# Slot lists in place of scattered tokens, and two matrix products in other stages

## The edit

- Routing no longer scatters the normalized rows. They are stored in token order to a table `xtab` (whose row 0 is zero). For each batch of tiles TensorE builds a list, place by place, of the token that stands there: a product of a one-hot of the place's row in a tile of 128 places with a one-hot of its column, weighted by the token's number plus one. The experts gather their rows by that list, 8 indirect DMAs of 128 rows for each of 8 experts, and their results go out over the sync queue. The zero fill of the old buffer is gone.
- The W0 product goes from the relations stage to the first gather stage, where it is added in PSUM to the transposed sums. The transposed, normalized x is stored to DRAM for that and loaded again.
- The product with the second layer's W goes from the combine stage (before the gather) to the second gather stage (after the sums). The combine stage stores normalized rows scaled by `dinv`, and writes each tile's own row, transposed, into `accT` in place of the zeros that the second gather stage started from.

```diff
@@ stage_relations
                     def store(t, u):
+                        rest(k, sp, S["xt"], t + 2)
+                        sp.dma_start(k.xnt[bass.ds(t * P, P)], xnT[:, u].rearrange("p k t -> p (k t)")).then_inc(s_n[u], 16)
...
-                        for a in range(2):
-                            hold(k, act, S["b"], t + 1)
-                            ins = act.activation(k.accT[:, a, bass.ds(t * P, P)], psb[:, a * P:(a + 1) * P],
-                                                 ACT.Identity, bias=k.biasT[:, a:a + 1])
...
-                        for a in range(2):
-                            for kk in range(2):
-                                mm = pe.matmul(psb[:, a * P:(a + 1) * P], w0[:, kk, a * P:(a + 1) * P], xnT[:, u, kk],
-                                               start=(kk == 0), stop=(kk == 1))
@@ stage_first
-                            pool.indirect_dma_start(
-                                k.buf, bass.IndirectOffsetOnAxis(ap=k.slot_write[:, t:t + 1].bitcast(U32), axis=0),
-                                xn[:, t % XN], None).then_inc(s_s[t % SR], 16)
...
+                        sp.dma_start(xw[:, t % XR].rearrange("p k t -> p (k t)"), k.xnt[t * P:(t + 1) * P]).then_inc(s_x[t % XR], 16)
...
+                                sp.dma_start(k.xtab[1 + t * P:1 + (t + 1) * P], xn[:, t % XN]).then_inc(s_s[t % SR], 16)
...
                         for kk in range(2):
-                            mm = pe.transpose(psa[:, kk * P:(kk + 1) * P], k.accT[:, kk, t * P:(t + 1) * P], k.ident[:])
+                            pe.matmul(psa[:, kk * P:(kk + 1) * P], k.accT[:, kk, t * P:(t + 1) * P], k.ident[:],
+                                      start=(kk == 0), stop=(kk == 1), is_transpose=True, skip_group_check=True)
+                        for kk in range(2):
+                            mm = pe.matmul(psa[:, 0:D], xw[:, t % XR, kk], k.w0[:, kk], start=False, stop=(kk == 1),
+                                           skip_group_check=True)
...
+                    def lists(b):
+                        n = batches[b][1] - batches[b][0]
+                        pe.wait_ge(S["rt"], ROUTE * (b + 1))
+                        for i in range(n):
+                            mm = pe.matmul(psc[:, P:P + EX * TB], at_row[:, i], at_col[:, i], start=(i == 0), stop=(i == n - 1))
+                        mm.then_inc(S["li"], 1)
...
+                        v.tensor_tensor(xb[:, t % XR], xb[:, t % XR], bias[:], ALU.add).then_inc(S["xw"], 1)
...
+                        link(v.tensor_tensor(full[:, 0:n], over_e(val, n), over_t(steps, n), ALU.is_ge))
...
+                        link(v.tensor_tensor(at_row[:, 0:n], along_free(P, n), over_n(row, n, P), ALU.is_equal))
+                        link(v.tensor_tensor(at_col[:, 0:n], along_free(EX * TB, n), over_n(col, n, EX * TB), ALU.is_equal))
+                        link(v.tensor_tensor(at_col[:, 0:n], at_col[:, 0:n], over_n(idk, n, EX * TB), ALU.mult))
@@ stage_experts
-                    sp.dma_start(xr[:, u], rows(e)).then_inc(s_x[u], 16)
...
+                        pool.indirect_dma_start(
+                            xr[:, e % 2, n], None, k.xtab,
+                            bass.IndirectOffsetOnAxis(ap=k.slot_token[:, e * TB + n:e * TB + n + 1].bitcast(U32), axis=0)
+                        ).then_inc(s_g[e % 2][n], 16)
...
+                for n in range(TB):
+                    at = (EX - 1) * CS + n * P
+                    sp.wait_ge(S["yc"], TB * (EX - 1) + n + 1)
+                    sp.dma_start(k.ybuf[at:at + P], ys[:, n]).then_inc(S["sc"], 16)
@@ stage_combine
-                    act.copy(xnT[:, t % 2], halves(pst[:, t % 2, 0:2 * P])).then_inc(S["xt"], 1)
-
-                def table(t):
...
+                    act.activation(xs[:, t % XR], xo[:, t % XR], ACT.Identity, bias=rstd[:, t % 2, 3:4],
+                                   scale=rstd[:, t % 2, 2:3]).then_inc(S["xn"], 1)
+
+                def own(t):
+                    act.wait_ge(S["tp"], t + 1)
+                    act.copy(tile(t), halves(pst[:, t % 2, 0:2 * P])).then_inc(S["own"], 1)
...
-                        mm = pe.matmul(psm[:, t % 2, 0:D], xnT[:, t % 2, kk], w[:, kk], start=(kk == 0), stop=(kk == 1))
@@ stage_second
-                            mm = pe.transpose(psa[:, t % 2, kk * P:(kk + 1) * P], k.accT[:, kk, t * P:(t + 1) * P], k.ident[:])
+                            mm = pe.matmul(psa[:, t % 2, 0:D], k.accT[:, kk, t * P:(t + 1) * P], wg[:, kk],
+                                           start=(kk == 0), stop=(kk == 1))
```

More of the change, by code:

```diff
@@ L135, in _, with stage_edges @@
                                     base=0, pattern=[[1, P]], channel_multiplier=-1))
-def stage_edges(k, x, src, dst, etype, W_r, W0_w, W0_b):
+def stage_edges(k, x, src, dst, etype, W_r, W0_w):
     nc, NG = k.nc, k.NG
@@ L239, in _ @@
                 act.dma_start(w0raw[:], W0_w.rearrange("(a p) i -> p a i", p=P)).then_inc(s_w0, 16)
-                with nc.allow_non_contiguous_dma("one bias of each column"):
-                    act.dma_start(k.biasT[:], W0_b.rearrange("(a p) -> p a", p=P)).then_inc(s_w0, 16)
                 for u in range(4):
@@ L588, in _ @@
                         deg.wait_sp(sp)
+                    sp.wait_ge(s_n[0], 16 * (NR // 2 + 2))
+                    sp.wait_ge(s_n[1], 16 * (NR // 2 + 1))
                     sp.wait_ge(s_h[0], 32 * (NR // 2 + 1) + 16)
@@ L593, in _ @@
                 def _(pool):
+                    pool.memset(k.accT[:], 0.0).then_inc(S["z"], 1)
                     pool.wait_ge(S["xn"], 1)
[L595 to L601, removed]
                     pool.dma_start(k.ybuf[k.EX * k.CS:], k.zpad[:, 0:k.D]).then_inc(s_f[0], 16)
-                    pool.wait_ge(s_f[0], 16 * 5)
-                    pool.wait_ge(s_f[1], 16 * 4)
+                    pool.dma_start(k.xtab[0:1], k.zpad[0:1]).then_inc(s_f[1], 16)
+                    pool.wait_ge(S["z"], 1)
+                    pool.wait_ge(s_f[0], 16)
+                    pool.wait_ge(s_f[1], 16)
                 @block.vector
@@ L767, in stage_first @@
     nm = ("tok", "ld", "x0", "x1", "x2", "x3", "tp", "a", "st", "var", "std", "rec", "nm", "xn", "t2", "xt", "lg",
-          "rt", "ex", "pe", "sl")
+          "rt", "ex", "pe", "sl", "xw", "li", "la")
     S = {n: k.sem("g_" + n) for n in nm}
     s_x = [S[f"x{u}"] for u in range(XR)]
-    s_s = [k.pool_dma_sem(f"g_s{u}") for u in range(SR)]
+    s_s = [k.sem(f"g_s{u}") for u in range(SR)]
+    TB = k.CS // P
     with ExitStack() as st:
@@ L910, in _ @@
                     pool.memset(xn[:, :, D:k.DB], 0.0).then_inc(S["tok"], 1)
-                    pool.iota(tok_i[:], pattern=[[P, NT]], base=EX * k.CS, channel_multiplier=1).then_inc(S["tok"], 1)
+                    pool.iota(tok_i[:], pattern=[[P, NT]], base=1, channel_multiplier=1).then_inc(S["tok"], 1)
                     pool.wait_ge(S["tok"], 2)
                     pool.tensor_copy(tok[:], tok_i[:]).then_inc(S["tok"], 1)
[L915 to L921, removed]
-                            pool.indirect_dma_start(
-                                k.buf, bass.IndirectOffsetOnAxis(ap=k.slot_write[:, t:t + 1].bitcast(U32), axis=0),
-                                xn[:, t % XN], None).then_inc(s_s[t % SR], 16)
                     for g in slots:
@@ L972, in _ @@
                                 load(t + XR)
+                        for b in ended(g - 10):
+                            sp.wait_ge(S["sl"], b + 1)
+                            for t in range(*batches[b]):
+                                sp.wait_ge(S["xn"], t + 1)
+                                sp.dma_start(k.xtab[1 + t * P:1 + (t + 1) * P], xn[:, t % XN]).then_inc(s_s[t % SR], 16)
+                    for u in range(SR):
+                        sp.wait_ge(s_s[u], 16 * len(range(u, NT, SR)))
                 @block.tensor
@@ L1044, in _ @@
                             logits(t)
+                        for b in ended(g - 8):
+                            lists(b)
                         for b in ended(g - 6):
@@ L1218, in _ @@
                             build(g + 1)
+                        for b in ended(g - 9):
+                            fold(b)
                         for b in ended(g - 7):
@@ L1239, in stage_experts @@
     FB, TB = F // P, CS // P
[L1240 to L1243, removed]
+    nm = ("b", "bt", "bc", "w0", "w1", "v0", "v1", "c0", "c1", "tp", "tc", "h", "hc", "y", "yt", "yg", "yc", "sc", "n", "m", "z")
+    S = {n: k.sem("x_" + n) for n in nm}
+    s_w, s_v, s_c = ((S[a + "0"], S[a + "1"]) for a in ("w", "v", "c"))
+    s_g = [[k.pool_dma_sem(f"x_g{u}{n}") for n in range(TB)] for u in range(2)]
     halves = [(a, min(a + 512, k.CAP)) for a in range(0, k.CAP, 512)]
@@ L1265, in weights @@
             queue.dma_start(b2s[:, u], b2[e:e + 1].rearrange("o d -> (o d)").partition_broadcast(P)).then_inc(s_c[u], 16)
-        rows = lambda e: k.buf[e * CS:(e + 1) * CS].rearrange("(a p) d -> p a d", p=P)
```

(78 more changed lines are left out.)

192 lines of the change are left out of this document (92 added, 100 removed).

## The computation

```python
# layer 1: relational graph layer on xn = layernorm(x)
h_all = einsum('nd,rdo->rno', xn, W_r)                       # 16 products per row
msg = h_all[edge_type, src] / deg[edge_type, dst][:, None]
x = x + segment_sum(msg, dst) + xn @ W0_w.T + W0_b
# layer 2: mixture of 8 experts on xn = layernorm(x), each with C = 977 places
idx = argmax(softmax(xn @ gate_w + gate_b)); prb = the largest probability
pos = rank of the token among those of its expert; kept = pos < C
buf[idx, pos] = xn                                           # dropped where not kept
ybuf = relu(buf @ w1 + b1) @ w2 + b2                         # per expert
x = x + nan_to_num(ybuf[idx, min(pos, C - 1)] * (prb * kept))
# layer 3: graph layer on xn = layernorm(x), dinv = 1 / sqrt(in-degree + 1)
h = xn @ W
x = x + leaky_relu(segment_sum(dinv[src] * dinv[dst] * h[src], dst, with self loops) + b)
# layer 4: one LSTM layer over the rows, and a mix of its outputs
```

## The kernel as it stood

| what | us |
|---|---|
| median of 3 runs (lowest, highest) | 4293.77 (4289.6, 4295.48) |
| the profiled execution | 4290.27 |
| its span, first to last instruction | 4287.7 |
| TensorE busy in the span (matmul) | 3575.4 |
| VectorE, GpSimd, ScalarE busy | 1847.8, 1636.3, 900.6 |

### Its profile

One profiled execution on the slowest core, in us unless ns is written; L12 is line 12 of the kernel. 1 busy time (PEld: TensorE's weight loads), 2 busy tenths in 40 slices (PEclk: granted clock), 3 DMA queues, 4 the chain that ended last, 5 costly groups with the idle time before them and its releaser, 6 DMA issues. The chain is left out here.

```text
span 4287.7 us, 61539 instructions
## 1 busy us (share of the span) xinstructions
PE 3575.4 (83%) x19781; PEld 2791.4 (65%) x19781; DVE 1847.8 (43%) x5651; ACT 900.6 (21%) x2499; POOL 1636.3 (38%) x1757
## 2 busy tenths in 40 slices
PE   6999999888887787769999655667677779999996
PEld 3555444477777677756666545555555559999996
DVE  4445400134444444542333642233445554444687
ACT  2333333200000011112222310000000003444453
POOL 1000000177777777750000357777777750000000
PEclk9999999977777887769999887887888899999998
DMA  5333343333444444432221443444455554433333
GB/s 218 135 127 135 119 171 150 134 112 113 114 116 117 118 118 121 120 94 91 82 82 51 141 154 104 121 133 137 150 159 172 171 173 147 154 109 114 108 108 108
DMA packets 213143, 546.88 MB, mean 128 GB/s; under 512 B 42849, under 2 KB 111310, under 8 KB 197975
## 3 DMA queue, kind: packets, MB, share of 16 engines
q1 hardware_dynamic: 125448, 301.92, 20.8%
q0 software_dynamic: 83344, 235.84, 18.9%
q10 hardware_dynamic: 4032, 5.24, 0.4%
HBM read 363.45 MB, written 178.97 MB: 127 GB/s over the span
## 5 line engine op out<-in xcount | busy, mean ns | idle before, releaser
L1672 POOL DMA_INDIRECT b_msg<-scratch_gtab,k_src_row x784 | 762.2, 972 | 267.9 <-issue 260.9
L932 POOL DMA_INDIRECT a_msg<-scratch_hrel,k_rel_row x784 | 751.5, 959 | 240.8 <-issue 236.5
L1721 PE MATMUL b_ps<-b_hit,b_msg 128*128 128x128 f32 x3136 | 497.4, 325 | 299.1 <-DMA b_msg<-scratch_gtab,k_src_row 290.6
L996 PE MATMUL a_ps<-a_hit,a_msg 128*128 128x128 f32 x3136 | 558.0, 351 | 195.3 <-DMA a_msg<-scratch_hrel,k_rel_row 186.9
L1721 PEld LDWEIGHTS b_ps<-b_hit,b_msg 128*128 128x128 f32 x3136 | 465.4, 235 | 362.3 <-issue 277.6
L713 PE MATMUL r_psm<-k_w,r_xnT 128*128 128x512 f32 x1568 | 693.7, 596 | 3.3 <-ACT r_hst L671 2.4
L996 PEld LDWEIGHTS a_ps<-a_hit,a_msg 128*128 128x128 f32 x3136 | 518.0, 258 | 227.6 <-DVE a_hit L1102 114.7
L2099 PE MATMUL l_psg<-k_hall,k_whhT 128*128 128x128 f32 x4672 | 566.2, 279 | 5.6 <-DVE k_hall L2216 5.4
L2099 PEld LDWEIGHTS l_psg<-k_hall,k_whhT 128*128 128x128 f32 x4672 | 543.6, 193 | 13.3 <-DVE k_hall L2216 5.9
L713 PEld LDWEIGHTS r_psm<-k_w,r_xnT 128*128 128x128 f32 x1568 | 292.0, 191 | 334.7 <-issue 331.5
L671 ACT COPY r_hst<-r_psm 128x512 f32<-128x512 f32 x392 | 229.4, 586 | 417.3 <-PE r_psm L713 417.3
(11 more groups left out here) (267 smaller groups left out, 3698.3 us busy)
## 6 DMA issues: line engine op xcount, KB each, us to landing
scratch_hrel<-r_hst SPq DMA_DIRECT2D x98, 1024.0 KB
l_xr<-scratch_xrow SPq DMA_DIRECT2D x146, 512.0 KB, 3.6
scratch_xrow<-n_xs SPq DMA_DIRECT2D x50, 512.0 KB, 3.1
a_msg<-scratch_hrel,k_rel_row POOLq DMA_INDIRECT x784, 2.8
b_msg<-scratch_gtab,k_src_row POOLq DMA_INDIRECT x784, 2.8
scratch_buf<-k_zpad POOLq DMA_DIRECT2D x8, 1056.0 KB, 7.3
scratch_ybuf<-x_ys POOLq DMA_DIRECT2D x8, 1024.0 KB
x_xr<-scratch_buf SPq DMA_DIRECT2D x7, 1056.0 KB, 5.4
```

Source lines behind the costliest of these rows:

```text
L932: pool.indirect_dma_start(msg[:, q, j], None, table, bass.IndirectOffsetOnAxis(ap=rows_of[:, g, j:j + 1].bitcast(U32), axis=0)).then_inc(s ...
L996: mm = pe.matmul(ps[:, u, kk, 0:WIN], msg[:, g % SL, j, kk * P:(kk + 1) * P], hit[:, u, j], start=(j == 0), stop=(j == PER - 1))
L1672: pool.indirect_dma_start(msg[:, q, j], None, k.gtab, bass.IndirectOffsetOnAxis(ap=k.src_row[:, g, j:j + 1].bitcast(U32), axis=0)).then_in ...
L1721: mm = pe.matmul(ps[:, u, kk, 0:WIN], msg[:, g % SL, j, kk * P:(kk + 1) * P], hit[:, u, j], start=(j == 0), stop=(j == PER - 1))
```

## On the chip

Change in run time: -2.5%.

The kernel after takes 4180.33 us (median of 4 runs, 4178.51 to 4191.65). The kernel before took 4291.69 us beside it (4 runs, 4289.42 to 4295.48). The ratio is 0.9746, with a 95% interval of 0.9735 to 0.9758: 111 us faster. The profiled execution's span falls from 4287.7 to 4176.8 us, that is by 110.9 us.

The account below looks back on a forecast made before the run. It took TensorE to limit the relations stage, GpSimd's gather issue the first gather stage and VectorE's sums the combine stage. Savings of 54.6 + 48 + 13 + 4 = 120 us gave 4174 us, range 4140 to 4215.

Parts of the forecast that it names:

- The W0 product, forecast 54.6 us: Relations stage: TensorE is the limit, idling 3.3 us before the W_r products, so moving W0 out saves its 54.6 us.
- W0 and the lists in the first gather stage, forecast to be free: First gather stage: TensorE has room for both, idling 105 of 540 us; its clock of 0.78 should rise.
- The strongest way to the other side: First gather stage: TensorE and VectorE become the limit, lengthening it about 100 us, some 4325 us; slower was given 0.04.
- The scatters, forecast 51 us of the stream less 3 for the tail: First gather stage: 40 scatters at 1.28 us leave GpSimd's stream, 51 us; taken as 48 because the tail gains work.
- The combine stage, forecast 13 us: Combine stage: gathers wait for VectorE's sums, 1.96 us a tile; one product and copy fewer bring about 1.7, saving 13 us.
- The experts, forecast 4 us less: Experts' end: the first combine gather waits 5.83 us for their last store; storing in pieces saves 4 us.
- a term put at nothing: Experts: their 64 gathers run while TensorE is saturated and cost only the first one, which the sum leaves out.
- The second gather stage, forecast unchanged: Second gather stage: bound by its own gathers, it keeps its time.

## Looking back

### Why the prediction was right, and where its terms were not

The forecast was 4174 us (4140 to 4215), from a sum of 120 us saved; 4180.33 us were measured, with 111 us saved. The main cause holds: three limits of three stages lost work. The first gather stage lost the scatters' issues from GpSimd's stream (44.0 us), the relations stage lost the W0 product from a full TensorE (39.9 us), and the combine stage lost a product from a ring of hand-overs between ScalarE and TensorE (28.2 us). These make 112.1 us; the other stretches give 1 us back, and the profiled span fell by 110.9. But two terms were missed by 15 us each, in opposite directions, and two smaller ones by 6 and 3 us: that the sum is nearer than its parts is luck.

**The W0 product, forecast 54.6 us, measured 39.9.** The mechanism was right: TensorE has next to no idle time in the relations stage (3.3 us before the products with W_r), so what leaves it shortens it. With the product put back there alone the kernel took 4217.78 us, 37.5 us more. The size was off because the term took the product's busy time as its price. In the trace the records of neighbouring matmuls overlap: the row of W0 lasts 1.05 us, and the next row begins 0.89 us after its start. From tile to tile the stage needs 14.85 us with W0 and 13.95 us without, which is 49 × 0.90 = 44.1 us. Of this the stage gives back 4 us, 3.4 of them at its ends: the first W_r product begins at 44.28 us instead of 42.85, and from TensorE's last product to the first gather pass 13.3 us (790.0 to 803.29) instead of 11.3 (831.8 to 843.16). The Trainium skill, "Perfetto Trace Analysis", section "Identifying the Most-Contended Engine", says that matmul busy time is a poor measure of how near TensorE is to its peak, because pipelined instructions look smaller in the trace. No run here measures that nearness. As a price the busy time was a poor measure too, and here it is too large, 54.6 us for work worth 44.1.

**W0 and the lists in the first gather stage, forecast to be free.** They were, nearly. TensorE's busy time in 540 us of that stage (960 to 1500 us before, 920 to 1460 after) rises from 435.46 to 450.63 us and its granted clock from 0.78 to 0.83, as forecast. Taking W0 out of the stage again shortens the stream of gathers by 4.7 us only. The lists were not taken out alone. The strongest way to the other side, TensorE or VectorE becoming the limit there and 4325 us, did not come (its 100 us were not worked out from any row): of the 241.7 us between the gathers, 233.1 are issue and 8.2 a wait for TensorE, where it was 4.0 before.

**The scatters, forecast 51 us of the stream less 3 for the tail, measured 44.0 plus 0.7.** The mechanism was right. With indirect stores of the rows put back in GpSimd's order, and nothing else, the kernel took 4231.26 us, 50.9 us more. There the stream from the first to the last gather is 49.2 us longer, though its gathers take 3.0 us less, so the scatters are worth some 52 us of it. Of these about 8 came back in the gathers themselves: 784 of them took 759.3 us instead of 751.5, with a mean of 968 ns instead of 959. In the four kernels of the experiments that mean lay between 963 and 973 ns, and no run isolates why. The tail kept its length (40.18 us before, 39.45 after), but not because the list product and the longer routing are free: with the indirect stores back it took 42.72 us. So the stores' going took 3.3 us off it, and the lists and the routing put some 2.5 us on, an estimate from 42.72 less 40.18. The Trainium skill, "Perfetto Trace Analysis", section "DMA Optimizations", advises to spread DMAs over the engines that can issue them where making descriptors is the bottleneck. The trace agrees: sent by the sync queue, the same rows no longer cost the 50.9 us.

**The combine stage, forecast 13 us, measured 28.2.** Here the step failed that read the gathers' waits as waits for VectorE's work. VectorE was the last engine named, but it was itself waiting: for ScalarE (24.6 us in the stage before), and that for TensorE (43.3 us). Before, and in the kernel with the W product put back, a tile took 1.96 us, the length of one round: ScalarE's copy of the transposed rows, TensorE's product of 1.13 us, ScalarE's scaling, the next copy. The forecast took one product and one copy off a chain and came to 1.7 us. What happened is that the ring was gone, and the pace fell to what VectorE needs by itself. From the first tile's sum to the last one's passed 95.43 us before and 72.80 us after, 22.6 us of the 28.2; 5.4 more went behind the last sum (15.73 to 10.33 us), for which the forecast had no term. The timeline of VectorE of the kernel after, one tile and the start of the next (start, duration, what):

```profile
2341.60 0.43 DVE L1516 TENSOR_TENSOR c_xo<-k_accT,c_yr 128x256 f32<-128x256 f32 x1
2342.06 0.43 DVE L1518 BATCH_NORM_STATS2 c_stats<-c_xo 128x6 f32<-128x256 f32 x1
2342.52 0.18 DVE L1520 BATCH_NORM_AGGREGATE c_mv<-c_stats 128x2 f32<-128x6 f32 x1
2342.62 0.14 DVE L1527 RECIPROCAL c_rstd<-c_rstd 128x1 f32<-128x1 f32 x1
2342.80 0.16 DVE L1529 TENSOR_TENSOR c_rstd<-c_rstd,k_dinv 128x1 f32<-128x1 f32 x1
2342.99 0.16 DVE L1531 SCALAR_TENSOR_TENSOR c_rstd<-c_mv,c_rstd 128x1 f32<-128x1 f32 x1
2343.10 0.42 DVE L1516 TENSOR_TENSOR c_xo<-k_accT,c_yr 128x256 f32<-128x256 f32 x1
```

No row names a wait, and the tile takes 2343.10 - 2341.60 = 1.50 us. The busy times of the stage say the same (us, then busy us and count of TensorE, its weight loads, VectorE, ScalarE, GpSimd; granted clock, DMA share, GB/s). Before:

```profile
2394.00:2508.00 114.00, 71.59 (x294) 50.06 (x294) 69.46 (x245) 57.91 (x172) 47.03 (x49) 0.89 0.57 173
```

and after:

```profile
2311.00:2397.00 86.00, 33.80 (x98) 14.23 (x98) 67.90 (x295) 56.86 (x148) 52.44 (x49) 0.50 0.74 226
```

VectorE and ScalarE have as much to do as before, and the stage is 28 us shorter: what went was waiting. With the product back in this stage alone the stage took 114.92 us again and the kernel 4215.93 us. With the product there but ScalarE's and TensorE's orders swapped it took 106.37 us, and the kernel 4206.15 us: the order in which the hand-overs stand is worth some 9 of the 29 us, and taking the product out is worth them all. Whether another order would win more with the product in place was not tried.

**The experts, forecast 4 us less, measured 1.8 us more.** The forecast's saving came: from TensorE's last product to the first combine gather passed 10.63 us before (2383.53 to 2394.16) and, with the last results stored in pieces, 6.84 us after (2304.58 to 2311.42), 3.8 us less. But the start gave back more. The step that failed is a term put at nothing: the forecast held that the experts' gathers cost only the first one, and gave that one no place in the sum. From the stage's start (a memset on GpSimd) to TensorE's first product with w1 passed 12.35 us before (1925.16 to 1937.51) and 18.30 us after (1840.59 to 1858.89). TensorE's first rows of the stage (start, duration, what, idle before), before:

```profile
1926.98 0.69 PE L1294 MATMUL x_pst<-k_ident,x_xr 128*128 128x128 f32 x2 [13.94 <-DMA x_xr<-scratch_buf]
```

and after:

```profile
1847.48 0.69 PE L1312 MATMUL x_pst<-k_ident,x_xr 128*128 128x128 f32 x2 [8.73 <-DMA x_xr<-scratch_xtab,k_slot_token]
```

Before, eight plain loads fetched the first expert's rows, and TensorE began on them 1.82 us after the stage's start. Now eight gathers 1.26 us apart fetch them, and TensorE begins 6.89 us after it, 6.2 us after the first gather was issued. So 5.1 of the 5.95 us are lost before the first rows are there: 1.4 of them because the gather is issued 0.68 us after the stage's start and the load was issued 0.73 us before it, the rest from issue to use (6.2 us instead of 2.5); why that takes so long is open. From the first product with w1 to the last with w2 both kernels take the same (446.0 and 445.7 us), so after that first expert the gathers are indeed hidden.

**The second gather stage, forecast unchanged, measured 1.0 us shorter.** The product that moved there takes 52.9 us of TensorE with no idle before it, and GpSimd's gathers set the time as they did.

### What to carry to other kernels

Price a matmul that leaves a saturated TensorE by the distance from tile to tile with and without it, not by its busy time: here 44 us against 54.6. Where engines pass a tile back and forth at a steady pace, look for the ring: follow each wait to the next until one comes back to an engine already passed, and add up its rows; a product removed from a ring takes its hand-overs along and the pace drops to the next limit, here from 1.96 to 1.50 us a tile. In a stream of gathers that sets a stage's time, each indirect store of 128 rows cost about 1.00 us and 0.30 us of issue here, so what can be addressed in order belongs on another queue.

### What the runs showed that was not expected

- In the combine stage of the kernel after, TensorE's granted clock is 0.50 of full speed, its level of 1.2 GHz of the two (1.2 and 2.4), where it was 0.89 before. TensorE waited 13.07 us for its first tile there and then worked 0.69 us in every 1.5. The transposes take 449 ns each instead of 288. It costs nothing, for VectorE sets the pace.
- In the same stage the gathers last 0.96 us for a while and then 1.20 us (2335.66 to 2350.66, again from 2359.83 to 2374.83), 1.07 us in the mean instead of 0.96. They come before VectorE needs them (it waits 6.9 us for them in the stage, 6.2 of that for the first tile), so this costs nothing either. What sets it is open.
- The mean of the message gathers differs from kernel to kernel with the same instructions, between 959 and 973 ns in the first gather stage and between 972 and 983 ns in the second. Over 784 of them 10 ns are 8 us, as much as the smaller terms of such a forecast.
